# The masked attention segment: normalising on VectorE, earlier places in the queues, two context buffers

## What was changed

- In turns whose tile belongs to the masked segment, the normalised rows `xn` of tile t+6 are written by VectorE, as the first instruction of its turn, and no longer by GpSimd at the end of the turn before.
- In those turns GpSimd's power moves ahead of the router's five small instructions and of the bias row's addition, behind `km`. It waits there for the variance of tile t+7.
- VectorE's mask bias moves from behind the variance to behind the statistics, ahead of the reciprocal.
- The context rows `cn` get two buffers, with a semaphore each, and are loaded one turn earlier. This holds for both cross-attention segments.

```diff
-def layernorm_scale(nc, pool, k, n, ln, out, ready_at):
-    pool.wait_ge(ln["rstd"], ready_at)
-    return nc.gpsimd.tensor_scalar(out, k.x[:, col(n), :].rearrange("p a d -> p (a d)"), ln["mv"][:, 0:1],
+def layernorm_scale(nc, eng, ops, k, n, ln, out, ready_at):
+    eng.wait_ge(ln["rstd"], ready_at)
+    return ops.tensor_scalar(out, k.x[:, col(n), :].rearrange("p a d -> p (a d)"), ln["mv"][:, 0:1],
                                    ln["r"][:, 0:1], ALU.subtract, ALU.mult)
...
-        cn = sb("cn", [P, D]) if cross else None
+        cn = [sb(f"cn{i}", [P, D]) for i in range(2)] if cross else None
...
             @block.sync
-                def body(t, before, first, masked):
+                def body(t, q, before, first, masked):
                     if not isinstance(t, int) or 0 <= t + 5 < nt:
-                        if not isinstance(t, int) or t + 5 > 0:
-                            wait(sp, s["t_done"], t + before + 5)
+                        if not isinstance(t, int) or t + 5 > 1:
+                            wait(sp, s["t_done"], t + before + 4)
                         elif before:
                             sp.wait_ge(s["t_done"], first)
-                        sp.dma_start(cn[:, :], ctx_in[col(t + 5), :, :].rearrange("a p d -> p (a d)")).then_inc(s["ctx_in"], 16)
+                        sp.dma_start(cn[1 - q][:, :], ctx_in[col(t + 5), :, :].rearrange("a p d -> p (a d)")
+                                     ).then_inc(s[f"ctx_in{1 - q}"], 16)
...
             @block.vector
+                    if live(t + 6) and at(t + 6, seg).route:
+                        wait(dve, s["t_done"], t + 5)
+                        layernorm_scale(nc, dve, nc.vector, k, tile_of(t + 6, seg), ln, xn[r % 2][:, :], ready_at=t + 7
+                                        ).then_inc(ln["normed"], 1)
                     if live(t + 3):
                         dve.wait_ge(s["visit_done"], visits(t, seg, span))
...
                         nc.vector.bn_stats(ln["st"][:, :], k.x[:, col(tile_of(t + LEAD, seg)), :].rearrange("p a d -> p (a d)")
                                            ).then_inc(ln["stats"], 1)
+                    if masked and live(t + 4) and at(t + 4, seg).mask_in is not None:
+                        dve.wait_ge(s["mask_in"], 32 * (n + 5))
+                        nc.vector.tensor_scalar(mb[r % 2][:, :, :, :], mi[:, :, :].unsqueeze(2).broadcast_to([P, 2, NPQ, S]), 0.0, MASKED,
+                                                ALU.is_equal, ALU.mult).then_inc(s["mb"], 1)
                     if live(t + 1):
                         dve.wait_ge(s["av_done"], t + 2)
...
                         layernorm_var(nc, ln)
-                    if masked and live(t + 4) and at(t + 4, seg).mask_in is not None:
-                        dve.wait_ge(s["mask_in"], 32 * (n + 5))
-                        nc.vector.tensor_scalar(mb[r % 2][:, :, :, :], mi[:, :, :].unsqueeze(2).broadcast_to([P, 2, NPQ, S]), 0.0, MASKED,
-                                                ALU.is_equal, ALU.mult).then_inc(s["mb"], 1)
...
             @block.gpsimd
+                def power(t):
+                    pool.wait_ge(ln["var"], t + LEAD + 1)
+                    wait(pool, ln["normed"], t + LEAD)
+                    nc.gpsimd.tensor_tensor(ln["ve"][:, :], ln["mv"][:, 1:2], ln["eps"][:, :], ALU.add).then_inc(ln["vare"], 1)
+                    pool.wait_ge(ln["vare"], t + LEAD + 1)
+                    nc.gpsimd.tensor_tensor(ln["r"][:, :], ln["ve"][:, :], ln["half"][:, :], ALU.pow).then_inc(ln["rstd"], 1)
...
                         last.then_inc(s["km_done"], 1)
+                    if live(t + LEAD) and at(t + LEAD, seg).route:
+                        power(t)
                     if routed(t - 1, seg):
                         mv, sh = mv2[(r + 1) % 2], shift2[(r + 1) % 2]
...
                         nc.gpsimd.tensor_tensor(xs, xs, at(t + 6, seg).bo, ALU.add).then_inc(s["biased"], 1)
-                    if live(t + LEAD):
-                        pool.wait_ge(ln["var"], t + LEAD + 1)
-                        wait(pool, ln["normed"], t + LEAD)
-                        nc.gpsimd.tensor_tensor(ln["ve"][:, :], ln["mv"][:, 1:2], ln["eps"][:, :], ALU.add).then_inc(ln["vare"], 1)
-                        pool.wait_ge(ln["vare"], t + LEAD + 1)
-                        nc.gpsimd.tensor_tensor(ln["r"][:, :], ln["ve"][:, :], ln["half"][:, :], ALU.pow).then_inc(ln["rstd"], 1)
+                    if live(t + LEAD) and not at(t + LEAD, seg).route:
+                        power(t)
+                    if live(t + LEAD) and not at(t + LEAD, seg).route:
                         wait(pool, s["t_done"], t + 6)
-                        layernorm_scale(nc, pool, k, tile_of(t + LEAD, seg), ln, xn[(r + 1) % 2][:, :], ready_at=t + LEAD + 1
+                        layernorm_scale(nc, pool, nc.gpsimd, k, tile_of(t + LEAD, seg), ln, xn[(r + 1) % 2][:, :], ready_at=t + LEAD + 1
                                         ).then_inc(ln["normed"], 1)
...
             @block.tensor
                         if at(t + 6, seg).ctx_in is not None:
-                            pe.wait_ge(s["ctx_in"], 16 * (t + 7 - (nt if isinstance(t, int) and t + 6 >= off else 0)))
-                            last = nc.tensor.transpose(ps_m[:, CN:CN + P], cn[:, :], ident)
+                            tile = tile_of(t + 6, seg) + (nt if t + 6 >= off else 0)
+                            q = tile % 2
+                            pe.wait_ge(s[f"ctx_in{q}"], 8 * (tile - q) + 16)
+                            last = nc.tensor.transpose(ps_m[:, CN:CN + P], cn[q][:, :], ident)
```

More of the change, by code:

```diff
@@ L678, in softmax_attention @@
                  "rstats", "rmv", "rve", "rpow", "rprod", "rshift", "rtail", "rxn", "rt_done", "l_done", "lg_sb", "order",
-                 "ex_out", "ranks", "rk_sb", "scattered", "totals"] * route + ["ctx_in"] * cross + ["mask_in", "mb"] * masked
+                 "ex_out", "ranks", "rk_sb", "scattered", "totals"] * route + ["ctx_in0", "ctx_in1"] * cross + ["mask_in", "mb"] * masked
         s = {n: k.sem(f"{tag}_{n}") for n in names}
@@ L765, in body @@
                                          ).then_inc(s["mask_in"], 16)
-                pipeline(sp, nt, 6, lambda t: body(t, 0, 0, False))
-                pipeline(sp, nt, 6, lambda t: body(t, off, nt, True))
+                pipeline_pairs(sp, nt, 6, lambda t, q: body(t, q, 0, 0, False))
+                pipeline_pairs(sp, nt, 6, lambda t, q: body(t, q, off, nt, True))
             @block.vector
```

## The computation

```python
def _layernorm(x, axis=-1, eps=1e-05):
    m = jnp.mean(x, axis=axis, keepdims=True)
    v = jnp.var(x, axis=axis, keepdims=True)
    return (x - m) / jnp.sqrt(v + eps)

def _L1_xattn_ref(query, key, value, mask, Wq, Wk, Wv, Wu, bu):
    ...
    q = jnp.einsum('bsd,hdk->bhsk', query, Wq) / scale
    k = jnp.einsum('bsd,hdk->bhsk', key, Wk) / scale
    v = jnp.einsum('bsd,hdk->bhsk', value, Wv)
    scores = jnp.einsum('bhsk,bhtk->bhst', q, k)
    scores = jnp.where(mask[:, None, :, :] == 0, jnp.float32(-1000000000.0), scores)
    attn = jax.nn.softmax(scores, axis=-1)
    out = jnp.einsum('bhst,bhtk->bhsk', attn, v)
    out = jnp.transpose(out, (0, 2, 1, 3)).reshape(query.shape[0], query.shape[1], D)
    return out @ Wu + bu
...
x = x + _L1_xattn_ref(_layernorm(x, axis=-1), ctx_1024, ctx_1024, mask_BxSxS2_ik1, ...)
x = x + _L1_ffn_ref(_layernorm(x, axis=-1), ...)
```

## The kernel as it stood

| | before |
|---|---|
| median of 3 runs | 1561.35 us (1557.88 to 1565.68) |
| the profiled execution's own time | 1559.2 us |
| its span in the profile | 1557.4 us |
| mean granted TensorE clock | 0.971 of full speed |
| TensorE matmul busy, whole span | 90% |
| TensorE busy, 850 to 900 us (self attention) | 49.87 of 50 us |
| TensorE busy, 900 to 1000, 1000 to 1100, 1100 to 1200 us (masked segment) | 87.21, 87.20, 87.23 us of 100 |
| VectorE busy in the same three stretches | 74.29, 75.22, 74.53 us of 100 |
| ScalarE busy in the same three | 64.81, 63.88, 64.06 us of 100 |
| GpSimd busy in the same three | 64.10, 79.10, 88.33 us of 100 |
| L835 (statistics of the next tile), 900 to 1240 us | 64 instructions |
| L416 on GpSimd, mean | 800 ns |
| L976 and L978 on GpSimd (the power), mean | 189 and 557 ns |

### Profiler output for the unedited kernel

How to read it: one execution, slowest core, us unless ns; L and a number is a source line. 1 busy time by engine, 2 the same in 40 slices (tenths; PEclk the granted TensorE clock), 3 DMA queues, 4 the chain that set the end, 5 groups by cost and what they waited for, 6 DMA issues and landing times. The chain is left out here.

```text
span 1557.4 us, 71973 instructions
## 1 busy us (share of the span) xinstructions
PE 1402.4 (90%) x26267; PEld 1116.4 (72%) x26268; DVE 1143.9 (73%) x3637; ACT 1015.9 (65%) x2819; POOL 918.6 (59%) x2258
## 2 busy tenths in 40 slices
PE   6999499999979999999999998888888986599997
PEld 4777388888854444458888886677777774599997
DVE  5888578888868888878898986677777776344443
ACT  6999277778858787877777775566666664133332
POOL 3554177777723434346777775678888886344443
PEclk9999699999989999999999999999999998799999
DMA  7993000000000000000000001011111110477774
GB/s 198 394 398 138 6 21 21 22 22 21 21 4 1 0 0 0 0 1 4 5 4 5 4 8 25 24 29 39 39 39 38 39 37 28 149 224 235 233 224 144
DMA packets 85358, 110.70 MB, mean 71 GB/s; under 512 B 33682, under 2 KB 62501, under 8 KB 85102
## 3 DMA queue, kind: packets, MB, share of 16 engines
q1 hardware_dynamic: 80494, 98.01, 19.8%
q0 software_dynamic: 4320, 8.53, 1.5%
q10 hardware_dynamic: 288, 0.50, 0.1%
HBM read 63.34 MB, written 44.12 MB: 69 GB/s over the span
## 5 line engine op out<-in xcount | busy, mean ns | idle before, releaser
L809 DVE TENSOR_REDUCE sx_mx<-sx_ps_s 128x8 f32<-128x512 f32 x384 | 253.6, 691 | 119.0 <-PE sx_ps_s L1131 110.8
L997 ACT ACTIVATE sx_pt<-sx_ps_s 128x512 f32<-128x512 f32 x384 | 228.5, 597 | 157.1 <-PE sx_ps_s L1131 133.2
L839 DVE RECIPROCAL sx_rden<-sx_ps_o 128x128 f32<-128x128 f32 x192 | 183.3, 955 | 15.9 <-PE sx_ps_o L1183 14.7
L954 POOL TENSOR_TENSOR sx_km<-sx_kt,const_sb 128x128 f32<-128x128 f32 x384 | 145.9, 401 | 72.8 <-ACT sx_kt L1021 32.4
L1391 PE MATMUL sx_ps_s<-w1t,ffn_xdt 128*128 128x512 f32 x384 | 177.1, 597 | 0.0
L416 POOL TENSOR_SCALAR sx_xn<-x_sb,sx_ln_mv,sx_ln_r 128x128 f32<-128x128 f32 x192 | 153.6, 800 | 33.8 <-POOL sx_ln_r L978 33.6
L1030 ACT ACTIVATE sx_qm<-sx_ps_j,sx_qb,const_sb 128x128 f32<-128x128 f32 x384 | 155.4, 464 | 0.0
L1044 ACT ACTIVATE sx_xct<-sx_ps_m 128x256 f32<-128x256 f32 (+3 forms) x203 | 96.0, 473 | 77.1 <-PE sx_ps_m L1203 53.0
L1114 PE MATMUL sx_ps_s<-sx_km,sx_qm 32*128 32x128 f32 x3072 | 141.2, 298 | 0.0
L1178 PE MATMUL sx_ps_o<-sx_pt,sx_vz 128*32 128x64 f32 x6144 | 126.0, 220 | 3.5 <-issue 2.2
L1183 PE MATMUL sx_ps_o<-sx_pt,const_sb 128*32 128x128 f32 x3072 | 124.5, 275 | 0.6
(11 more groups left out here) (251 smaller groups left out, 3812.2 us busy)
## 6 DMA issues: line engine op xcount, KB each, us to landing
exp_w1b<-in_L_ffn_w_dram SPq DMA_DIRECT2D x71, 512.0 KB
x_sorted<-no_row SPq DMA_DIRECT2D x1, 34320.0 KB, 95.5
sx_cn<-in_ctx_dram SPq DMA_DIRECT2D x128, 64.0 KB
exp_xg<-x_sorted SPq DMA_DIRECT2D x71, 66.0 KB, 2.6
sx_mi<-in_mask_BxSxS_ik_dram SPq DMA_DIRECT2D x128, 32.0 KB
out_dram<-exp_y,exp_token POOLq DMA_INDIRECT x71
x_sorted<-x_sb,place POOLq DMA_INDIRECT x64, 2.4
x_sb<-in_x_dram SPq DMA_DIRECT2D x1, 512.0 KB, 5.2
```

The costliest lines, as they stand in the source:

```text
L809: nc.vector.tensor_reduce(mx[:, 2 * hf:2 * hf + 2, 0:4], ps_s[:, 2 * hf:2 * hf + 2, 0:256].rearrange("p j (c x) -> p j c x", x=S), axis=AX ...
L839: nc.vector.reciprocal(rden[:, :], ps_o[:, P:2 * P]).then_inc(s["rden"], 1)
L954: last = nc.gpsimd.tensor_tensor(km[(r + 1) % RING][:, b, :, :], kt[:, b, :].unsqueeze(1).broadcast_to([P, NPQ, S]), kmask.unsqueeze(2).br ...
L997: nc.scalar.activation(pt[r % 2][:, 2 * hf:2 * hf + 2, :, :, :].rearrange("p j b h q -> p j (b h q)"), ps_s[:, 2 * hf:2 * hf + 2, 256:512] ...
```

## Forecast, written ahead of the run

TensorE set the pace at 5.31 us a turn; new rings would take back most of the some 40 us gain. Mean turn about 5.15 us, 0.16 us times 64 saving 10 us: likeliest 1551 us, 8 in 10 between 1529 and 1566.

## Timing with the edit

Change in run time: +3.5%.

The changed kernel takes 1614.72 us (median of 4 runs, 1610.82 to 1617.65) against 1559.94 us for the kernel before on the same chip: a ratio of 1.0352, 95% interval 1.0316 to 1.0388. It is slower by about 55 us.

What follows compares the result with a forecast made beforehand.

Steps and rivals of the forecast that it cites:

- The waits removed: Masked segment: the change removes TensorE's waits for the mask bias, 32.1 us in all, and for context rows, 7.0 us.
- The gain of 40 us: Masked segment: if nothing else bound, removing both TensorE waits would save some 40 us, to about 1522 us.
- A new ring through GpSimd and ScalarE: Masked segment: waits return as a ring, with the power between `km` and the router's instructions, taking 5.1 us.
- ScalarE's ring: Exponentials, `kt`, `km`, router, ScalarE's normalising: 4.36 us before, 5.1 us with the power's 0.19 and 0.56 us.
- VectorE's ring: Variance, power, VectorE's normalising, largest scores, next variance: about 5.0 us, some 0.4 us more in half of the turns.
- VectorE's load: Masked segment: VectorE's normalising adds 0.34 us to its ring, and ranking some 0.4 us in half of the turns.
- The other side: Masked segment: both rings bind in different turns, turn 5.45 us, 9 us more, 1570 us; slower by over 0.5%: 0.13.
- The turn before: Masked segment before the change: TensorE sets the pace, a turn takes 340/64 = 5.31 us, matmuls fill 87%, 4.63 us.

## Looking back

### Why the prediction was wrong

**The main cause.** The changed kernel is 55 us slower (1614.72 against 1559.94) because moving the layer norm's power ahead of the router's five instructions on GpSimd closed a ring of waits through three engines: variance (VectorE), power, router shift (GpSimd), router normalising and first exponentials (ScalarE), second of the two largest-score instructions (VectorE), next variance. Before, the power stood behind the router's instructions, so a late variance did not hold up the shift of that turn. One round took 6.80 us in the trace, and turns with the router took 6.77 us on average, where the segment's first turns, before the router has work, took 4.77; over the whole segment the mean turn rose from 5.70 to 6.54 us, and 63 times 0.84 is 53 us. Three runs show it. With the move of the power alone, made in the kernel before, it took 1621.31 us against 1563.31, though there a chain through TensorE was part of it. With the power alone put back, the changed kernel took 1535.31 us. With ScalarE's router normalising alone moved behind the next exponentials, so that this one link is gone, it took 1513.55 us, 101 us less.

**The waits removed: right.** The prediction said that the change takes away TensorE's wait for the mask bias and most of that for the context rows. The first is gone from the trace after, the second fell from 7.0 to 2.8 us between 900 and 1240 us, and with these two parts alone the kernel took 1531.91 us, 31 us below the kernel before. The gain of 40 us that the prediction allowed if nothing else bound was read from a stretch that leaves out the segment's end; over the whole segment the wait for the mask bias is 40.3 us, and not 32.1, as the waits of the kernel before from 900 to 1320 us show:

```profile
PE sx_ps_s L1086 <- DVE sx_mb L851: 40.3, 57, 1.1
```

With the ring cut by moving the router normalising, all parts together gave 50 us (1513.55 against 1563.31); how much of this the added move brings by itself is open.

**A new ring through GpSimd and ScalarE: seen, but with a wait left out; this is the step that failed.** The prediction let the ring run from the exponentials over `kt` and `km` (ScalarE's copy of the keys and GpSimd's masking of them) to the power, the router and the next exponentials, and priced it at 5.1 us, below a turn. So it took the power to start when `km` is done. The trace shows the power starting 1.92 us after the end of `km`, when the variance comes. The variance was late because VectorE takes the largest scores in two halves, and the second waits for ScalarE's first exponentials, `dve.wait_ge(s["exp_done"], 2 * t + 5)` in the code. In the kernel before, this wait costs nothing that the trace shows. The prediction counted ScalarE's ring (5.1 us) and VectorE's ring (5.0 us) as two, each with its own length. They share this wait and the power, and the path that counts goes through the long half of each: 0.52 + 0.63 us on ScalarE, 3.12 on VectorE, 2.53 on GpSimd, 6.80 us in all. Of the 3.12 us an estimated 0.36 came from two small VectorE instructions that ran slower beside GpSimd's `km`, which the prediction did not count either.

**VectorE's load: not the cause.** The prediction priced the normalising at 0.34 us and it measured 0.344. It put VectorE's own ring at 5.0 us, and at 0.4 more in half of the turns for the ranking. That was if anything too long: with that ring whole and only ScalarE's link taken out, the mean turn was 4.97 us. With all of VectorE's new work kept and the power back in its place the kernel was faster than before by 28 us (1535.31 against 1563.31), so VectorE had the room. The normalising on VectorE brought nothing there either: without it, the same kernel took 1531.91 us.

**The other side: direction named, mechanism and size not.** The strongest way to a slower kernel was put as both rings binding in different turns, 5.45 us a turn and 1570 us. They bind in the same turn, in series.

**The turn before: mis-sized.** The prediction's 5.31 us came from 64 instructions of the next tile's statistics in 900 to 1240 us. That stretch holds turns of the self-attention segment too; the first mask bias starts at 939.7 us. From the mask bias's own first and last start the mean turn was 5.70 us. So the turns before had more room than the prediction gave them, and both of its rings lay further below the turn than it thought; the ring that it missed did not.

### What to carry to other kernels

Before an instruction moves forward in an in-order queue, list all that stands behind it in its new place, and follow each of those to the other engines until the way comes back to what the moved instruction waits for. A wait that costs nothing in the trace before can be a link of such a ring, as VectorE's wait for the first exponentials was here, so links must be taken from the code and not only from the trace. Where two rings share a wait, look for the longest path through both, and do not only compare their lengths one by one. And a late result need not do harm by itself: here the router's shift still came late when the instruction that waits for it had been moved behind the next turn's first ones, and that move took 101 us off the kernel that the ring had slowed.

### What the runs showed of the hardware

Two small VectorE instructions, the pair behind the largest scores (`sx_mx` to `sx_mx`), took about twice their time after the change. Rows of the view by line, 980 to 1240 us (busy us, mean ns, then idle before), first of the kernel before, then after:

```profile
L822 DVE TENSOR_TENSOR sx_mx<-sx_mx 128x16 f32<-128x16 f32 x46 | 8.1, 175 | 1.6
```

```profile
L827 DVE TENSOR_TENSOR sx_mx<-sx_mx 128x16 f32<-128x16 f32 x38 | 14.8, 389 | 1.3
```

The second of the pair rose from 175 to 325 ns. In one turn of the changed kernel GpSimd's two `km` instructions, 389 ns each, run from 1105.71 to 1106.45 us; VectorE's first small one starts at 1105.72 and ends at 1106.13, its second runs from 1106.17 to 1106.49, until `km` has ended. With the ring cut by moving the router normalising, they took 179 and 175 ns on average in the same stretch; in its turn at 1103.31 us `km` started only at 1104.34. So the ring carried some 0.36 us (389 + 325 - 175 - 175 ns) that came only from the two engines meeting, by an estimate from these means 23 us over 63 turns. The Trainium skill, page "SBUF — State Buffer", section "Who interferes with whom", says that a VectorE instruction with two SBUF inputs contends with a GpSimd instruction that reads SBUF, and that the order in which they issue decides which of them is held up. The trace agrees, with 0.41 us for the instruction that started 0.01 us behind `km`; in the kernel before, one that started 0.01 us ahead of it took 0.17 us:

```profile
1009.01 0.17 DVE L824 TENSOR_TENSOR sx_mx<-sx_mx 128x16 f32<-128x16 f32 x1
1009.02 0.79 POOL L954 TENSOR_TENSOR sx_km<-sx_kt,const_sb 128x128 f32<-128x128 f32 x2 [1.91 <-ACT sx_kt L1021]
```

A reason to order the exponentials and the second largest at all: they read the same PSUM banks, and the Trainium skill, page "PSUM — Partial Sum Buffer", section "PSUM bank collisions raise a hardware error", says that ScalarE and VectorE may not read one bank at the same time. No run here shows it; taking that wait away was not tried.
